# When the cell matrix is zeroed: ranges counted one by one, later zeros held until the attribute maxima are read

**Trace summary.** How to read it: one execution, slowest core, us unless ns; L and a number is a source line. 1 busy time by engine, 2 the same in 40 slices (tenths; PEclk the granted TensorE clock), 3 DMA queues, 4 the chain that set the end, 5 groups by cost and what they waited for, 6 DMA issues and landing times.

```text
span 3134.0 us, 38477 instructions
## 1 busy us (share of the span) xinstructions
PE 2612.0 (83%) x15409; PEld 1444.4 (46%) x15409; DVE 1689.7 (54%) x1880; ACT 1264.4 (40%) x2580; POOL 821.0 (26%) x629
## 2 busy tenths in 40 slices
PE   3646888888888519999988799989999989899896
PEld 2323444444444314544444445555556655555543
DVE  6488999999999715555555453121122252223314
ACT  0117777777777317666666322011011121212203
POOL 3000077878887862322222000000000000000000
PEclk9777999999999859999999899999999999999897
DMA  9999932222222247777776523323322223332341
GB/s 299 378 403 405 398 27 19 19 16 18 18 19 15 4 92 238 253 241 241 241 236 197 152 64 111 107 76 99 107 86 98 78 92 123 109 115 94 97 147 62
DMA packets 210339, 438.27 MB, mean 140 GB/s; under 512 B 85004, under 2 KB 128765, under 8 KB 209929
## 3 DMA queue, kind: packets, MB, share of 16 engines
q1 hardware_dynamic: 133504, 404.68, 38.3%
q0 software_dynamic: 60368, 17.44, 6.8%
q10 hardware_dynamic: 16281, 13.61, 1.8%
HBM read 287.68 MB, written 147.98 MB: 139 GB/s over the span
## 4 chain that ended last, share of the span: by engine, by line
PE 49%; POOL 14%; SPq 11%; DMA 8%; issue 6%; DVE 6%; ACT 4%; ACTq 1%; DVEq 0%; POOLq 0%
PE psum L1123 25%; POOL cell_mat L564 14%; PE psum L1071 11%; SPq L393 11%; PE psum L1003 6%; DMA cell_mat<-ROW 6%; ACT Q L707 3%; PE psum L1017 2%; DVE Q L1506 2%; DMA Q<-cell_mat 1%; PE psum L1140 1%; ACT Q L698 1%; PE psum L1150 1%; PE psum L1028 1%; DVE ROW L1500 1%
## 5 line engine op out<-in xcount | busy, mean ns | idle before, releaser
L1123 PE MATMUL psum<-FR 125*128 125x500 f16 (+1 forms) x4200 | 823.3, 355 | 20.8 <-DVE FR L1560 20.8
L1461 DVE TENSOR_SCALAR AR<-Q,ROW 128x3125 f16<-128x3125 f16 x391 | 722.5, 1902 | 8.1 <-PE psum L960 0.9
L564 POOL DMA_INDIRECT cell_mat<-ROW x391 | 611.5, 1564 | 314.3 <-SPq L397 162.6
L955 PE MATMUL psum<-AR,Q 128*128 128x500 f16 x2346 | 570.7, 379 | 139.0 <-DVE AR L1461 122.6
L1123 PEld LDWEIGHTS psum<-FR 125*128 125x128 f16 x4200 | 387.6, 98 | 430.0 <-issue 45.4
L1587 DVE SCALAR_TENSOR_TENSOR Q<-psum,small,ROW 128x1000 f32<-128x1000 f32 (+1 forms) x42 | 48.2, 1147 | 713.8 <-PE psum L1123 713.7
L1506 DVE SCALAR_TENSOR_TENSOR Q<-Q,small 125x1000 f16<-125x1000 f32 (+1 forms) x175 | 250.6, 1436 | 252.0 <-ACT Q L707 251.7
L955 PEld LDWEIGHTS psum<-AR,Q 128*128 128x128 f16 x2346 | 198.9, 98 | 361.4 <-DVE AR L1461 129.9
L707 ACT ACTIVATE Q<-Q,small 125x1000 f16<-125x1000 f32 (+1 forms) x175 | 262.1, 1497 | 106.4 <-DMA Q<-cell_mat 105.6
L1071 PE MATMUL psum<-wl,Q 128*125 128x256 f32 (+1 forms) x1100 | 286.8, 401 | 5.7 <-ACT Q L764 3.0
L573 POOL CAST Q<-Q 128x500 f16<-128x500 f32 (+1 forms) x175 | 172.7, 987 | 431.9 <-DMA Q<-cell_mat 425.6
(11 more groups left out here) (303 smaller groups left out, 2758.9 us busy)
## 6 DMA issues: line engine op xcount, KB each, us to landing
cell_mat<-SA SPq DMA_DIRECT2D x38, 3000.0 KB, 29.2
Q<-cell_mat SPq DMA_DIRECT2D x150, 750.0 KB, 5.3
FR<-count_mat SPq DMA_DIRECT2D x180, 625.0 KB, 3.8
count_mat<-Q SPq DMA_DIRECT2D x150, 125.0 KB, 4.9
FR<-in_edge_attr POOLq DMA_DIRECT2D x13, 960.0 KB, 10.0
Q<-in_edge_attr SPq DMA_DIRECT2D x34, 256.0 KB, 2.7
cell_mat<-ROW POOLq DMA_INDIRECT x391
Q<-cell_mat SPq DMA_DIRECT2D x25, 187.5 KB, 2.6
```

The costliest lines, as they stand in the source:

```text
L564: pool.indirect_dma_start(out=cell_mat, out_offset=bass.IndirectOffsetOnAxis(ap=at[c % VALS][:, k:k + 1], axis=0), in_=vals[c % VALS][:, k ...
L955: pe.matmul(a, own_attr, onehot[t % 3][:, t0:t0 + nt], start=t == 0, stop=t == ET - 1, skip_group_check=True)
L1123: last = pe.matmul(a[:, hh, 0:w], parts[:, c, t, f], slot(m, j)[0:P, i_, :], start=t == 0 and c == 0, stop=t == NT - 1 and c == 1, skip_gr ...
L1461: dve.tensor_scalar(onehot[t % 3], iota16, dst_c[:, t:t + 1], None, ALU.is_equal).then_inc(S["onehot_ready"], 1)
```

**Old kernel.**

| what | value |
|---|---|
| time, median of 3 runs | 3136.09 us (3133.57 to 3142.41) |
| profiled execution: its own time / its span | 3135.89 us / 3134.0 us |
| busy share of the span: PE, VectorE, ScalarE, GpSimd | 83%, 54%, 40%, 26% |
| chain that ended last, GpSimd at the scatter (L564) | 14% of the span |
| chain that ended last, SyncE's queue at the zeros (L393) | 11% of the span |
| scatters (L564), busy and mean of one | 611.5 us, 1564 ns |
| moved by the DMA engines in most of the first 390 us | 378 to 405 GB/s |
| moved in the slices from about 400 to 1000 us | 15 to 27 GB/s |
| a 256 KB attribute load by SyncE (page, part 6) | 2.7 us from issue to landing |

**Task.**

```python
src = jax.random.randint(..., (50000,), 0, 3125, jnp.int32)
dst = jnp.minimum((3125 * jax.random.uniform(..., (50000,)) ** 2.0).astype(jnp.int32), 99999)
_o = jnp.argsort(dst, stable=True)
src = src[_o]
dst = dst[_o]
...
# layer 0, after normalising the features to h
a_in = jax.ops.segment_sum(feat_in[src] * iw[:, None], dst, num_segments=N)
a_out = jax.ops.segment_sum(feat_out[dst] * ow[:, None], src, num_segments=N)
# layer 1
agg = jax.ops.segment_sum(x[src] + edge_attr @ We[l].T + be[l], dst, num_segments=n) * inv_deg
# layers 2 and 3: graph convolutions over the same edges, with loops
```

**Patch.** SyncE counts a range as zeroed while it goes on issuing: before the first slab of range g it waits for range g - 2 and counts it; the last two are counted at the end. The first slab of range 1 (the second of seven) is issued only when 12 of the 13 full loads of attributes have been read by VectorE for their maxima. VectorE takes the first three of these maxima before it uses the sum of the input rows for the mean, and GpSimd issues loads 2 to 4 ahead of its store of the normalised features.

```diff
--- before.py
+++ after.py
@@ -63,6 +63,7 @@
     PEAK_LOADS = 13
     PEAK_TILES = EM // PEAK_LOADS
     EARLY = 14
+    PEAKS_EARLY = 3
     FULL = EM // EC
     REACH = 7
     RT = -(-ET // REACH)
@@ -386,15 +387,22 @@
             sp.wait_ge(S["raw_in"], 16 * 4 * LAYERS)
             sp.dma_start(flat_cells[3 * DUMP:3 * DUMP + 3 * 512].rearrange("(p a) -> p a", p=2), zero_block[0:2, 0:768]).then_inc(zero_in[0], 16)
             slabs = [0] * NR
+
+            def range_done(r):
+                sp.wait_ge(zero_in[r], 16 * (slabs[r] + (r == 0)))
+                sp.sem_inc(S["ranges_zeroed"], 1)
             for j in range(3 * DUMP // SLAB + 1):
                 k = REPEAT if j < 3 * DUMP // SLAB else LAST_ZERO
                 g = min(r for r in range(NR) if j * SLAB < 3 * N * COLS * (r + 1) or r == NR - 1)
+                if g >= 2 and not slabs[g]:
+                    range_done(g - 2)
                 slabs[g] += 1
+                if g == 1 and slabs[g] == 1:
+                    sp.wait_ge(S["peak_read"], PEAK_LOADS - 1)
                 sp.dma_start(flat_cells[j * SLAB:j * SLAB + 128 * ZERO * k].rearrange("(p k a) -> p k a", p=128, k=k),
                              zero_block.unsqueeze(1).to_broadcast([128, k, ZERO])).then_inc(zero_in[g], 16)
-            for r in range(NR):
-                sp.wait_ge(zero_in[r], 16 * (slabs[r] + (r == 0)))
-                sp.sem_inc(S["ranges_zeroed"], 1)
+            for r in (NR - 2, NR - 1):
+                range_done(r)
 
             for c in range(EARLY, CH):
                 sp.wait_ge(S["attr_lo"], c - 1)
@@ -534,12 +542,14 @@
 
             def load_peaks(i):
                 pool.dma_start(peak_buf[i % 2].rearrange("p (t a) -> p t a", a=EA), attr_main[:, i * PEAK_TILES:(i + 1) * PEAK_TILES, :]).then_inc(peak_in[i % 2], 16)
-            for i in range(2):
+            for i in range(2 + PEAKS_EARLY):
+                if i >= 2:
+                    pool.wait_ge(S["peak_read"], i - 1)
                 load_peaks(i)
             pool.wait_ge(S["stat"], 3)
             for lo, hi in ((0, K0), (K0, P)):
                 pool.dma_start(by_node(h_d)[lo:hi], Xn[lo:hi]).then_inc(S["h_kept"], 16)
-            for i in range(2, PEAK_LOADS):
+            for i in range(2 + PEAKS_EARLY, PEAK_LOADS):
                 pool.wait_ge(S["peak_read"], i - 1)
                 load_peaks(i)
             pool.wait_ge(S["peak_read"], PEAK_LOADS - 1)
@@ -1354,6 +1364,15 @@
             over = lambda v: v.unsqueeze(1).to_broadcast([P, NT, D])
             dve.wait_ge(S["reach_step"], 2)
             dve.tensor_scalar(need, psum[0:1, 7, 0:REACH], 1.0, None, ALU.add).then_inc(S["reach_ready"], 1)
+            def attr_peak(i):
+                dve.wait_ge(peak_in[i % 2], 16 * (i // 2 + 1))
+                n, v = (128, peak_buf[i % 2]) if i < PEAK_LOADS else (TAIL, peak_buf[i % 2][0:TAIL, 0:EA])
+                dve.tensor_reduce(peaks_a[0:n, 0, i:i + 1], v, AX.X, ALU.max)
+                last_ = dve.tensor_reduce(peaks_a[0:n, 1, i:i + 1], v, AX.X, ALU.min)
+                last_.then_inc(S["peak_read"], 1)
+
+            for i in range(PEAKS_EARLY):
+                attr_peak(i)
             dve.wait_ge(S["out_done"], 1)
             link(dve.tensor_scalar(mean_b, outp(0)[:, 0:D], 1.0 / N, None, ALU.mult))
             link(dve.tensor_tensor(Xn, Xn, over(mean_b), ALU.subtract))
@@ -1382,12 +1401,8 @@
                     dve.tensor_reduce(peaks_f[:, 0, g, b:b + 1], v, AX.XY, ALU.max)
                     dve.tensor_reduce(peaks_f[:, 1, g, b:b + 1], v, AX.XY, ALU.min)
 
-            for i in range(PEAK_LOADS + 1):
-                dve.wait_ge(peak_in[i % 2], 16 * (i // 2 + 1))
-                n, v = (128, peak_buf[i % 2]) if i < PEAK_LOADS else (TAIL, peak_buf[i % 2][0:TAIL, 0:EA])
-                dve.tensor_reduce(peaks_a[0:n, 0, i:i + 1], v, AX.X, ALU.max)
-                last = dve.tensor_reduce(peaks_a[0:n, 1, i:i + 1], v, AX.X, ALU.min)
-                last.then_inc(S["peak_read"], 1)
+            for i in range(PEAKS_EARLY, PEAK_LOADS + 1):
+                attr_peak(i)
                 if i in FEATURES_AFTER:
                     feature_peaks(FEATURES_AFTER[i])
             dve.wait_ge(S["peak_read"], PEAK_LOADS + 1)
```

**Predicted.** GpSimd's last scatter was taken to bound the stage: 49 scatters beside zeros by 437 us, then 342 at 1.95 us (667 us), ending near 1104 us, 42 us sooner; 3092 us predicted, range 3055 to 3124.

**After the run.** The kernel now needs 0.91% less time.

The changed kernel took 3107.97 us (median of 4 runs, 3104.61 to 3112.93) against 3136.06 us before, a ratio of 0.9909 (95% interval 0.9889 to 0.9928): 28 us saved. The forecast was 3092 us, in a range of 3055 to 3124.

What follows compares the result with a forecast made beforehand.

Steps and rivals of the forecast that it cites:

- the end of the zeros: SyncE's zero slabs: resume near 186 us and finish near 437 us instead of 383 us.
- the row of scatters: GpSimd's 391 scatters end the stage; last one near 1104 us, 42 us sooner, won one to one by the kernel.
- the count of zeroed ranges: GpSimd's start: it idled 162.6 us for this count; counting as ranges finish releases the first 112 scatters once values exist.
- VectorE sets the start: VectorE's values: maxima end near 196 us, one-hots begin near 227 us, first values come near 254 us.
- the early maxima put the mean back: VectorE before the mean: three early maxima cost about 14 us, a load under zeros among them.
- VectorE's 30.49 us wait for the third attribute load: VectorE's attribute maxima: loads shared DMA engines with zeros; with zeros held back these waits nearly vanish.
- The pace beside zeros: Scatters beside zeros: two in flight at 7.5 us each, 3.75 us a scatter, 49 done by 437 us.
- VectorE would bind: If scatters beside zeros hold 2 us, VectorE's last values come 33 us sooner: about 80 us saved, 3056 us.
- pairs of scatters would take 16 us to land: Under saturated queues, 23 scatters are done by 437 us; row ends near 1155 us: 3144 us; chance of slower 0.07.

**Why the prediction was right in its path and took the end of the zeros too early.**

**The main cause.** The kernel gained because each range is counted while later ranges are still being zeroed, so that scatters run beside the zeros of later ranges instead of after all of them. Counting alone, with nothing else changed, took 3099.99 us against 3139.02 us (ratio 0.9874); holding the zeros and taking three maxima early, without the counting, took 3188.53 us (ratio 1.0158). Holding the zeros gave part of it back: the change without the hold took 3097.61 us (ratio 0.9870 against 0.9909 for the whole change).

**What is bound.** The prediction said that the row of scatters ends the stage and that each microsecond won there is won by the kernel. That held: the last scatter starts 28.6 us sooner, the kernel is 28.1 us faster. The 3092 us take the 42 us off the profiled span of 3134.0 us; off the kernel's time of 3136 us they give 3094.

**What releases the scatters.** The prediction said that the count of zeroed ranges freed them and that VectorE would then set their start, near 254 us. The wait for the count is gone, and VectorE sets the start; the early maxima put the mean back by 11.8 us (63.6 to 75.3 us), where 14 were forecast. But the first scatter came at 266.6 us: the maxima ended at 203.9 us, not near 196 (a load behind the store of the features made VectorE wait 9.24 us, the features themselves 6.10 us), and the first scatter followed the one-hots by 31.7 us, not 27. One reading was wrong here. The prediction put VectorE's 30.49 us wait for the third attribute load down to the zeros on the DMA engines, and expected it nearly to vanish. With the zeros held and no maximum ahead of the mean that wait was still 19.55 us: only about 11 us of it went with the zeros. What stayed was the wait for a load that GpSimd issues just behind its store of the features.

**The pace beside zeros.** The forecast was 3.75 us a scatter, two in flight at 7.5 us each; measured are 3.92 us. Here the trace tells DMA from engine: GpSimd's issue is 1551 ns on either side of 458 us, while the time from issue to landing falls from 7.0 us to 3.5, with two in flight. Windows of the kernel before (first) and after (second), with busy time and count of each engine, granted clock, share of the DMA engines and GB/s, show VectorE as busy in one as in the other, and PE too, while GpSimd has 35 issues in the first and 19 in the second:

```profile
383.00:458.00 75.00, 62.12 (x476) 32.69 (x474) 73.91 (x66) 53.99 (x159) 55.28 (x35) 1.00 0.39 69
```

```profile
383.00:458.00 75.00, 61.43 (x468) 32.16 (x465) 74.13 (x62) 53.33 (x158) 29.66 (x19) 1.00 0.94 342
```

The slower pace goes with 342 GB/s on the DMA engines instead of 69, and it lasted until the last slab had landed, at 458.3 us. The Trainium skill, "DMA: Bandwidth & Descriptors", section "Issuing engines are not separate DMA queues", says that transfers started by ScalarE, SyncE or GpSimd run on the same 16 DMA engines and interleave; the traces agree, with scatters landing in 7.0 us beside SyncE's zeros and in 3.5 us just behind them.

**The term that was mis-sized: the end of the zeros.** The prediction had the scatters back at full pace at 437 us; it was 458.5 us. 8 us of the 21 are the later resumption: the load whose maximum opens the way for the zeros was read at 194 us, not at 186. The other 13 are an end taken too early. In the trace before, 383 us was when SyncE had issued its last slab, not when the slabs had landed: that slab's issue began at 375.0 us and it landed 24.6 us later, at 399.6 us. The first scatters there started at 384.1, 386.1, 391.7 and 393.6 us, still in slow pairs, and the steady pace began at 398.8 us.

```profile
L393 SPq DMA_DIRECT2D cell_mat<-SA x39: 617/7899/22676, 43.2 to 375.0; - x39
```

```profile
cell_mat<-SA SPq DMA_DIRECT2D x1, 1000.0 KB, 24.6
```

In the changed kernel the slabs resumed 8 us later than forecast and were issued in 4 us less, so that SyncE was done at 440.9 us; the last slab landed 17 us after that, at 458.3 us. The same step showed in the run with zeros held, early maxima and all ranges counted at the end: SyncE let the first scatter go at 437.1 us, the last slab landed at 453.3 us (25.0 us after 428.3), and the full pace came at 454 us. From 458.5 us the last 342 scatters took 658.6 us, to 1117.1 us; the forecast had 342 x 1.95 = 667 us from 437 us, 1104. A later start of 21.5 us less 8 us of a better pace is the 13 us that were missed. So 42 us were forecast and 28.6 came, with the count of scatters beside the zeros (49) right only by luck, because its start and its end were both late.

**Why the hold costs.** With a pace of 3.9 us beside zeros and 1.93 us behind them, by these two paces each microsecond by which the zeros end later costs about half a microsecond at the end of the row (1 - 1.93/3.92), and each by which the first scatter starts sooner wins the other half; this is an estimate. SyncE held the zeros for 107.6 us, until 194.3 us, and meanwhile the DMA engines were far from full: from 104 to 124 us they moved 61 GB/s and from 150 to 195 us 178 GB/s, where the kernel before moved 376 and 398. Against the change without the hold, it moved the end of the zeros from 403 to 458.5 us (55.5 x 0.51 = 28 us lost) and the start from 290.6 to 266.6 us (24 x 0.49 = 12 us won), a net loss of 16 us; measured were 11 us at the last scatter.

**The two ends that were named.** That VectorE would bind (about 3056 us) did not happen, as the last values were ready 66.5 us before the last scatter. That pairs of scatters would take 16 us to land (3144 us) did not happen either: beside the zeros they took 7.0 to 9.1 us.

**What to carry to other kernels.**

Where a consumer waits for a whole fill, let the producer report each part as it lands; here this alone brought 39 us, where the whole change brought 28. Clearing the DMA engines for one reader is paid for later if the cleared work has an end that something waits for: weigh how much the waiting work advances beside it (here half its pace) before postponing it. And take the end of a long fill from the landing of its last transfers, or from the pace of what follows, not from the moment at which its issuing engine is free.

**What the runs showed of the hardware.**

Beside the 3 MB fills a small scatter (128 rows of 12 bytes), one of two in flight, took 7.0 to 9.1 us from its issue to its landing, against 3.5 us just after them. The slow landing goes with a fill still in flight and not only with a full rate: from 451 to 458 us, with the last slab not yet landed, the DMA engines moved 25 GB/s at a busy share of 0.19, and the scatter issued at 451.08 us still took 7.04 us. What holds it in these last microseconds is not shown. Window of the kernel after:

```profile
451.00:458.00 7.00, 6.06 (x46) 3.10 (x44) 7.00 (x5) 4.50 (x15) 3.10 (x2) 1.00 0.19 25
```

The fills gave up little to the scatters: with counting alone SyncE had issued its last slab at 385.6 us, 24 scatters beside the slabs, and before the change at 383.1 us, with none. The Trainium skill, "DMA: Bandwidth & Descriptors", section "Queues, rings and completion order", says that a DMA engine takes turns between the queues at the granularity of a packet; that fits a small transfer that waits behind large ones at each turn while the fills run at full rate, but no view here shows single packets.

Taking the zeros away did not make the store of the features fast. With the zeros held, its 3000 KB part landed in 19.9 us instead of 27.2, and the two loads queued behind it in 24.0 us instead of 34.2 (median). The DMA engines were 0.89 busy at 223 GB/s, where the kernel before moved 405 from 255 to 370 us, nearly all of it zeros. Windows of the kernel after:

```profile
124.00:150.00 26.00, 22.84 (x68) 11.02 (x67) 10.66 (x7) 9.04 (x29) 0.97 (x2) 0.89 0.89 223
```
